# Bias of the second layer: from a TensorE product and a ScalarE copy to one VectorE instruction, for three of four token tiles

## The chip, the cores and the metric

The kernel runs on one core of a Trainium2 chip. The metric is the device time of one execution in microseconds (us). The engines of the core run side by side and wait for one another through semaphores: TensorE (PE; its weight loads are listed apart as PEld), VectorE (DVE), ScalarE (ACT), GpSimd (POOL) and SyncE (SP), which here only issues DMAs.

## What is computed

A gated cross-attention step and a gated feed-forward layer over 512 tokens (2 batches of 256) of width 512. The part that the change touches is the feed-forward layer, with inner width 1792. Its operands are quantised to fp8 in chunks of 128 and back. Cut to that part, the reference is:

```python
Xd  = quant_dequant_fp8(X)                      # X: normalised tokens, 512 x 512
D   = Xd @ W0d.T + bias0                        # first layer, 512 x 1792
D   = gelu(D)                                   # to bf16
Dd  = quant_dequant_fp8(D)                      # per row and chunk of 128
E   = Dd @ W1d.T + bias1                        # second layer, 512 x 512
E   = E.astype(bfloat16)
out = x + tanh(g_ffn) * E
```

quant_dequant_fp8 takes the largest magnitude of each row's chunk of 128, divides by it, rounds to fp8 and multiplies back. Tokens are worked on in four tiles of 128, numbered i = 0 to 3 here.

## The kernel before

Every operand of the two layers is quantised in **groups**, 25 in all (g = 0 to 24): seven for W0, two for the tokens, eight for W1 and last eight for D, two for each token tile (g = 17 and 18 for tile 0, up to 23 and 24 for tile 3; the first has 8 chunks of 128 columns, the second 6). A group goes down a line of engines:

- DVE finds each chunk's largest magnitude (`amax`, L427), floors it (L436), inverts it (L443) and divides (`divide`, L454, into `zz` or `cs`).
- ACT makes a rounded copy `big` (`large`, L640). The difference `tt` = `zz` - `big` (`subtract`) is made by POOL (L327) or by DVE (L464). Groups 22 to 24 are subtracted by DVE alone; of group 21 POOL makes the first unit of four chunks and DVE the second.
- POOL also builds the diagonal scale matrices `diag` (L317), one instruction for each group, in group order.
- PE turns the group round and scales it by pairs of small products with `diag` (`turn`, L795 and L796, 12 or 16 products), and ACT copies the result from PSUM to SBUF (`move`, L658). A unit of four chunks is the grain of these waits: PE starts a unit as soon as its `tt` is there.

PE's order in the second layer is: `turn(g)`, then `second(g - 1)`. `second` (L834) multiplies the D group with W1 into a PSUM bank, `EBANKS[i % 2]`, which the program calls `ebank` for tiles 0 and 2 and `abank` for tiles 1 and 3. Ahead of the first group of each tile stands one more product (L830): a row of constants times the bias row `b1s`, which opens the accumulation, so that the bias is in the bank before the sum. So PE runs turn(18), bias, second(17), turn(19), second(18), turn(20), bias, second(19), turn(21), second(20), turn(22), bias, second(21), turn(23), second(22), turn(24), bias, second(23), second(24).

When a tile's sum is complete (semaphore `f2_done`), ACT evicts the bank to bf16 `eb` in one 128x512 instruction (`second`, L671; two halves for tile 3), which the trace shows under the name `lh`, since `eb` lies in that buffer. DVE then computes `xs` = `eb` * tanh(g) + `xs` (`finish`, L471) for all tiles at the end of its queue, and SP sends the result out. Each engine runs its instructions in the order in which they are written.

Of the kernel before, what the change touches and what calls it, by code (L numbers as in the profile page):

```python
# [5 lines left out]
ALU = mybir.AluOpType  # L6
ACT = mybir.ActivationFunctionType
# [3 lines left out]
BF16 = mybir.dt.bfloat16  # L11
# [4 lines left out]
P = 128  # L16
# [42 lines left out]
def gated_ffn(nc, x, ctx_in, g_xattn, g_ffn, s1, z1, s2, z2, W0, bias0, W1, bias1, out):  # L59
    B, S, H = x.shape  # L60
# [3 lines left out]
    TT = TOK // P  # L64
    TB = S // P
    HC = H // P
    IC = I // P
# [4 lines left out]
    G = len(groups)  # L72
    first_unit = [sum(len(u) for u in units[:g]) for g in range(G + 1)]
    D0 = next(g for g in range(G) if groups[g][0] == "d")
    XG = [g for g in range(G) if groups[g][0] == "x"]
    QW = 2 * UNIT
    INV = 1.0 / (FP8_MAX * FP8_MAX)
# [21 lines left out]
    SECOND_AT = {D0 + 2 * i + 4: i for i in range(TT) if D0 + 2 * i + 4 <= G}  # L99
# [5 lines left out]
    with ExitStack() as ctx:  # L105
        def sb(name, shape, dt):
            return ctx.enter_context(nc.sbuf_tensor(name, shape, dt))

        def sem(name):
            return ctx.enter_context(nc.semaphore(name))  # L110
# [5 lines left out]
        w1s = sb("w1s", [P, HC, I], BF16)  # L116
        b0s = sb("b0s", [1, I], BF16)
        b1s = sb("b1s", [1, H], BF16)
        prow = sb("prow", [1, 6], F32)

        ones = sb("ones", [1, P], F32)
# [2 lines left out]
        scale_row = sb("scale_row", [1, P], BF16)  # L124
# [35 lines left out]
        w1t = sb("w1t", [P, IC, H], F32R)  # L160
        dt_ = sb("dt_", [P, 2, IC, P], F32R)
# [8 lines left out]
        eb = lh[:, 0:2, :].bitcast(BF16)  # L170
# [7 lines left out]
        EBANKS = [ebank[:, :], abank[:, 1, :]]  # L178
# [13 lines left out]
        w0_in = [sem(f"w0_in{n}") for n in range(IC // 2)]  # L192
        w1_in = [sem(f"w1_in{h}") for h in range(HC)]
        bias_in = sem("bias_in")
        par_in = sem("par_in")
        const_ready = sem("const_ready")
        ident_step = sem("ident_step")
# [30 lines left out]
        d_ready = sem("d_ready")  # L228
        f2_done = sem("f2_done")
        e_ready = sem("e_ready")  # L230
        res_ready = sem("res_ready")
        out_sem = sem("out_sem")

# [6 lines left out]
        def ctx_half(n):  # L240

            c = n % 2 * (KC // 2)
            return n // 2, slice(c, c + KC // 2)
# [25 lines left out]
        @block.sync  # L269
        def _(sp):  # L270
            sp.dma_start(w0s[:, 0:2, :], w0_d[:, 0:2, :]).then_inc(w0_in[0], 16)
            for b in range(B):
                sp.dma_start(xs[:, b * TB:(b + 1) * TB, :], x_d[:, b * TB:(b + 1) * TB, :]).then_inc(x_in[b], 16)
            for n, v in enumerate((s1, z1, s2, z2, g_xattn, g_ffn)):
                sp.dma_start(prow[:, n:n + 1], v.rearrange("(a n) -> a n", a=1)).then_inc(par_in, 16)
            for n in range(2 * B):
                b, part = ctx_half(n)
                sp.dma_start(cs[:, b, part], ctx_d[:, b, part]).then_inc(ctx_sem[n], 16)
                if n:
                    sp.dma_start(w0s[:, 2 * n:2 * n + 2, :], w0_d[:, 2 * n:2 * n + 2, :]).then_inc(w0_in[n], 16)  # L280
            for n in range(2 * B, IC // 2):
                sp.dma_start(w0s[:, 2 * n:2 * n + 2, :], w0_d[:, 2 * n:2 * n + 2, :]).then_inc(w0_in[n], 16)
            sp.dma_start(b0s[:, :], bias0.rearrange("(a n) -> a n", a=1)).then_inc(bias_in, 16)
            sp.dma_start(b1s[:, :], bias1.rearrange("(a n) -> a n", a=1)).then_inc(bias_in, 16)
            for h in range(HC):
                sp.dma_start(w1s[:, h, :], w1_d[:, h, :]).then_inc(w1_in[h], 16)
            for i in range(TT - 1):
                sp.wait_ge(res_ready, i + 1)
                sp.dma_start(out_d[:, i, :], xs[:, i, :]).then_inc(out_sem, 16)
            for h, cols in enumerate(HALVES):  # L290
                sp.wait_ge(res_ready, TT + h)
                sp.dma_start(out_d[:, TT - 1, cols], xs[:, TT - 1, cols]).then_inc(out_sem, 16)
            sp.wait_ge(out_sem, 16 * (TT + 1))
# [65 lines left out]
        def _(dve):  # L359
# [11 lines left out]
            def spread(i):  # L371

                return mark(dve.bn_stats(stats[:, i, :], xs[:, i, :]))  # L373
# [41 lines left out]
            def amax(g):  # L415

                kind, k, c0, n = groups[g]
                if kind == "w0":
                    dve.wait_ge(w0_in[k], 16)
                elif kind == "x":  # L420
                    dve.wait_ge(xb_ready, 2 * k + 2)
                elif kind == "w1":
                    dve.wait_ge(w1_in[k], 16)
                else:
                    done = [m for m, (i, c, w) in enumerate(JOBS) if i == k and c < c0 + n][-1] + 1
                    dve.wait_ge(d_ready, done)
                at_amax[g] = mark(dve.tensor_reduce(am[:, g % AMS, 0:n], source(g).rearrange("p (c e) -> p c e", e=P),  # L427
                                                    AX.X, ALU.max, apply_absolute_value=True))
# [29 lines left out]
            def subtract(g):  # L458

                dve.wait_ge(big_ready, g + 1)  # L460
                c = sum(w for _, _, _, w in units[g][:SLICES[g]])
                for _, _, _, w in units[g][SLICES[g]:]:
                    cols = slice(c * P, (c + w) * P)
                    dve.tensor_tensor(tt[:, g % BUFS, cols], ZZ[g % len(ZZ)][:, cols], big[:, g % BUFS, cols],  # L464
                                      ALU.subtract).then_inc(t_dve, 1)
                    c += w

            def finish(i, cols, n):

                dve.wait_ge(e_ready, n)  # L470
                dve.scalar_tensor_tensor(out=xs[:, i, cols], in0=eb[:, i % 2, cols], scalar=th[:, 1:2],  # L471
                                         in1=xs[:, i, cols], op0=ALU.mult, op1=ALU.add).then_inc(res_ready, 1)

# [12 lines left out]
            last = spread(3)  # L486
# [20 lines left out]
            for n in range(9, ROOT_STEPS):  # L507
# [8 lines left out]
                                                    op0=ALU.mult, op1=ALU.mult))  # L516
            dve.wait_ge(dve_step, at_corner)
            dve.scalar_tensor_tensor(out=corner[:, 4:5], in0=corner[:, 2:3], scalar=float(H), in1=corner[:, 3:4],
                                     op0=ALU.mult, op1=ALU.add).then_inc(corner_ready, 1)
# [33 lines left out]
            for i in (2, 3):  # L553
                dve.wait_ge(x1_ready, i + 1)
                last = spread(i)
# [23 lines left out]
            for g in range(XG[1], G):  # L579
                if g + 3 < G:  # L580
                    amax(g + 3)
                if g + 2 < G:
                    invert(g + 2)
                if g + 1 < G:
                    divide(g + 1)
                if g + 3 < G:
                    floor_amax(g + 3)
                if g in ON_DVE:
                    subtract(g)
            for i in range(TT - 1):  # L590
                finish(i, slice(0, H), i + 1)
            for h, cols in enumerate(HALVES):
                finish(TT - 1, cols, TT + h)

        @block.scalar
        def _(act):
# [66 lines left out]
                act.activation(dact[:, i, c * P:(c + w) * P], FBANKS[n % 4][:, 0:w * P], ACT.Gelu,  # L663
                               scale=INV).then_inc(d_ready, 1)

            def second(i, cols):

                act.wait_ge(f2_done, i + 1)
                if i >= 2:
                    act.wait_ge(res_ready, i - 1)  # L670
                act.activation(eb[:, i % 2, cols], EBANKS[i % 2][:, cols], ACT.Copy, scale=INV).then_inc(e_ready, 1)  # L671

            act.wait_ge(const_ready, 1)
            act.activation(warm[:, :], ones[0:1, 0:2], ACT.Gelu)
# [33 lines left out]
            for g in range(XG[1], G + 1):  # L708
                if g >= MOVE_FIRST:
                    move(g - 1)  # L710
                if g + 1 < G:
                    large(g + 1)
                if XG[1] < g < MOVE_FIRST:
                    move(g - 1)
                for n in jobs_at.get(g - 1, ()):
                    gelu(n)
                if g in SECOND_AT:
                    second(SECOND_AT[g], slice(0, H))
            for i in range(len(SECOND_AT), TT - 1):
                second(i, slice(0, H))  # L720
            for cols in HALVES:
                second(TT - 1, cols)

        @block.tensor
        def _(pe):
# [96 lines left out]
            def second(g):  # L822

                _, i, c0, n = groups[g]
                bank = EBANKS[i % 2]
                if c0 == 0:
                    pe.wait_ge(d_ready, len(JOBS))
                    if i >= 2:
                        pe.wait_ge(e_ready, i - 1)
                    pe.matmul(bank, scale_row[:, :], b1s[:, :], start=True, stop=False)  # L830
                for j, (_, _, c1, w) in enumerate(units[g]):
                    pe.wait_ge(op_ready, first_unit[g] + j + 1)
                    for c in range(c1, c1 + w):
                        last = pe.matmul(bank, dt_[:, i % 2, c, :], w1t[:, c, :], start=False, stop=(c == IC - 1))  # L834
                if c0 + n == IC:
                    last.then_inc(f2_done, 1)

# [25 lines left out]
            for g in range(2, G):  # L863
# [7 lines left out]
                if g > D0:  # L871
                    second(g - 1)
            second(G - 1)


# [21 lines left out]
```

## Time and profile before

| | us |
|---|---|
| median of 3 runs | 102.9 (102.71 to 102.99) |
| the profiled execution | 102.66 |
| its span in the profile | 100.9 |

| engine | busy us | share of the span |
|---|---|---|
| PE | 83.8 | 83% |
| DVE | 85.1 | 84% |
| ACT | 73.1 | 72% |
| POOL | 71.9 | 71% |

The span is the stretch that the profiler's instruction records cover; 1.76 us of the profiled execution's time lie around it. Times in the trace are counted from the start of the span. Two neighbouring instructions of an engine overlap a little in the records, since the next one is counted from its start while the last results of the one before are still being written; the pace of an engine is therefore read from start to start.

### The profile page before, as it was taken

Reading aid. Unit: us, or ns where it says so; the run is one execution under the profiler, and the core shown is the slowest. Engines: PE = TensorE matmul, PEld = TensorE weight load, DVE = VectorE, ACT = ScalarE, POOL = GpSimd, SP = SyncE. Lnnn points to the kernel's source line nnn. Section 1 sums busy time; section 2 is a strip of 40 time slices with the busy share of each in tenths; the row PEclk is TensorE's granted clock in tenths of the full one; section 3 lists DMA queues with packets and bytes.
Section 4 is the critical chain, followed back from the end, with each engine's and each line's share of the span. In section 5 each row is a group of like instructions: output and inputs, shape, how many; then the busy total and the mean of one; then the engine's idle time right before and its main releaser. Section 6 shows DMA issues by size and latency. Waiting matters only on the chain.

```text
span 100.9 us, 1807 instructions
## 1 busy us (share of the span) xinstructions
PE 83.8 (83%) x605; PEld 55.1 (55%) x605; DVE 85.1 (84%) x179; ACT 73.1 (72%) x119; POOL 71.9 (71%) x77
## 2 busy tenths in 40 slices
PE   0019989999999954389999989999989999999950
PEld 0014543443666523276876665767567867778730
DVE  0599999999988999999999999999939999990221
ACT  5008989999969768139999699699699497744520
POOL 6145309999999477269999999999999999500000
PEclk9999999999999997555799999999999999999999
DMA  2999999910000000000000000000000000005023
GB/s 54 365 372 320 367 378 386 405 60 6 0 0 0 0 0 0 6 0 0 0 3 0 3 0 6 0 0 0 0 0 10 0 0 0 0 6 208 0 104 104
DMA packets 4857, 7.99 MB, mean 79 GB/s; under 512 B 366, under 2 KB 2415, under 8 KB 4848
## 3 DMA queue, kind: packets, MB, share of 16 engines
q1 hardware_dynamic: 4848, 7.87, 21.9%
q8 instruction: 5, 0.08, 0.3%
q14 instruction: 4, 0.03, 0.1%
HBM read 6.82 MB, written 1.05 MB: 78 GB/s over the span
## 4 chain that ended last, share of the span: by engine, by line
PE 52%; DVE 29%; ACT 8%; issue 5%; DMA 3%; DVEq 0%; SPq 0%; ACTq 0%
PE fbank L818 10%; PE tbank L795 8%; PE ebank L834 7%; PE abank L834 7%; PE tbank L796 7%; PE abank L818 5%; DVE stats L373 5%; DVE sbank L427 5%; DVE zz L454 4%; DMA xs<-in_x 3%; DVE xs L382 3%; ACT cq L601 2%; PE fbank L809 2%; DVE cs L454 2%; ACT big L640 2%
## 5 line engine op out<-in xcount | busy, mean ns | idle before, releaser
L317 POOL TENSOR_SCALAR_AFFINE_SELECT diag<-amf 128x1024 bf16<-128x1024 f32 (+1 forms) x25 | 26.7, 1073 | 7.4 <-DVE amf L436 7.4
L327 POOL TENSOR_TENSOR tt<-zz,big 128x512 f16<-128x512 f32 (+1 forms) x23 | 25.7, 1133 | 6.9 <-ACT big L640 6.8
L795 PE MATMUL tbank<-diag,tt 128*128 128x128 bf16 x166 | 23.4, 231 | 5.8 <-DVE tt L464 3.1
L795 PEld LDWEIGHTS tbank<-diag,tt 128*128 128x128 f16 x166 | 16.8, 103 | 12.6 <-issue 6.3
L796 PE MATMUL tbank<-diag,big 128*128 128x128 bf16 x166 | 23.3, 230 | 0.0
L640 ACT ACTIVATE big<-zz 128x1024 f16<-128x1024 f32 (+1 forms) x15 | 14.8, 990 | 10.3 <-DVE zz L454 10.3
L427 DVE TENSOR_REDUCE sbank<-w0s 128x8 f32<-128x1024 bf16 (+1 forms) x15 | 17.0, 1141 | 5.2 <-DMA w0s<-in_L_ffn_W 3.5
L796 PEld LDWEIGHTS tbank<-diag,big 128*128 128x128 f16 x166 | 17.2, 104 | 0.6 <-issue 0.3
L327 POOL TENSOR_TENSOR tt<-cs,big 128x512 f16<-128x512 f32 (+1 forms) x13 | 14.8, 1155 | 0.0
L640 ACT ACTIVATE big<-cs 128x1024 f16<-128x1024 f32 (+1 forms) x10 | 10.0, 1000 | 2.3 <-DVE cs L454 2.3
L818 PE MATMUL fbank<-w0t,xt 128*128 128x512 f32 x32 | 10.9, 477 | 0.0
L427 DVE TENSOR_REDUCE sbank<-w1s 128x8 f32<-128x1024 bf16 (+1 forms) x8 | 8.6, 1080 | 0.0
L471 DVE SCALAR_TENSOR_TENSOR xs<-lh,th,xs 128x512 f32<-128x512 bf16 (+1 forms) x5 | 3.0, 638 | 6.3 <-ACT lh L671 6.3
L454 DVE SCALAR_TENSOR_TENSOR cs<-w0s,sbank 128x1024 f32<-128x1024 bf16 (+1 forms) x7 | 7.9, 1131 | 0.2
L818 PEld LDWEIGHTS fbank<-w0t,xt 128*128 128x128 f32 x32 | 6.6, 224 | 2.5 <-issue 0.9
L658 ACT ACTIVATE w1t<-tbank 128x512 fp32r<-128x512 f32 (+1 forms) x16 | 7.9, 560 | 0.0
L658 ACT ACTIVATE w0t<-tbank 128x512 fp32r<-128x512 f32 x14 | 7.5, 590 | 0.3 <-PE tbank L796 0.3
L818 PE MATMUL abank<-w0t,xt 128*128 128x512 f32 (+1 forms) x32 | 7.7, 362 | 0.0
L733 PE MATMUL ebank<-cl,ident 128*128 128x512 bf16 x31 | 7.5, 379 | 0.0
L834 PE MATMUL ebank<-w1t,dt_ 128*128 128x512 f32 x28 | 7.5, 406 | 0.0
L464 DVE TENSOR_TENSOR tt<-zz,big 128x512 f16<-128x512 f32 (+1 forms) x7 | 7.1, 1030 | 0.2 <-ACT big L640 0.2
L834 PE MATMUL abank<-w1t,dt_ 128*128 128x512 f32 x28 | 7.2, 403 | 0.0
(106 smaller groups left out, 154.9 us busy)
## 6 DMA issues: line engine op xcount, KB each, us to landing
cs<-in_ctx SPq DMA_DIRECT2D x4, 512.0 KB, 5.9
w0s<-in_L_ffn_W SPq DMA_DIRECT2D x7, 256.0 KB, 7.7
w1s<-in_L_ffn_W SPq DMA_DIRECT2D x4, 448.0 KB, 8.9
xs<-in_x SPq DMA_DIRECT2D x2, 512.0 KB, 4.2
out<-xs SPq DMA_DIRECT2D x3, 256.0 KB, 2.4
out<-xs SPq DMA_DIRECT2D x2, 128.0 KB, 1.8
prow<-in_L_xattn_x_scale SPq DMA_DIRECT2D x2, 0.0 KB
prow<-in_L_xattn_x_zp SPq DMA_DIRECT2D x2, 0.0 KB
```

The costliest lines, as they stand in the source:

```text
L317: pool.affine_select(out=diag[:, g % BUFS, 0:n, :], in_=src, compare_op=ALU.is_equal, fill=0.0, base=0, pattern=[[0, n], [-1, P]], channel ...
L327: pool.tensor_tensor(tt[:, g % BUFS, cols], ZZ[g % len(ZZ)][:, cols], big[:, g % BUFS, cols], ALU.subtract).then_inc(t_pool, 1)
L427: at_amax[g] = mark(dve.tensor_reduce(am[:, g % AMS, 0:n], source(g).rearrange("p (c e) -> p c e", e=P), AX.X, ALU.max, apply_absolute_val ...
L454: dve.scalar_tensor_tensor(out=ZZ[g % len(ZZ)][:, 0:n * P].rearrange("p (c e) -> p c e", e=P), in0=source(g).rearrange("p (c e) -> p c e", ...
L464: dve.tensor_tensor(tt[:, g % BUFS, cols], ZZ[g % len(ZZ)][:, cols], big[:, g % BUFS, cols], ALU.subtract).then_inc(t_dve, 1)
L640: act.activation(big[:, g % BUFS, 0:n], ZZ[g % len(ZZ)][:, 0:n], ACT.Copy, scale=BIG).then_inc(big_ready, 1)
L658: act.activation(dst, src, ACT.Copy).then_inc(op_ready, 1)
L733: pe.matmul(bank, ident[:, :], src, start=True, stop=True)
L795: pe.matmul(dst, tt[:, q, cols], diag[:, q, c0 + c, :], start=True, stop=False)
L796: last = pe.matmul(dst, big[:, q, cols], diag[:, q, c0 + c, :], start=False, stop=True)
L818: last = pe.matmul(bank, xt[:, c, i * P:(i + 1) * P], w0t[:, c, c0 * P:(c0 + w) * P], start=False, stop=(c == HC - 1))
L834: last = pe.matmul(bank, dt_[:, i % 2, c, :], w1t[:, c, :], start=False, stop=(c == IC - 1))
```

## The change

For tiles 0 to 2 the bias product on PE and the eviction on ACT are taken out. DVE gets one `scalar_tensor_tensor` instead: it reads the PSUM bank, scales it, adds the bias from a copy of the row in all 128 partitions (`b1b`, 128x512 bf16), and writes `eb`. The copy is loaded by one more DMA on SP, behind the small bias loads and ahead of the W1 loads. The first product of `second` now opens the accumulation. Tile 3 keeps its bias product and ACT's two halves, with a semaphore of their own.

```diff
@@ sync @@
+            sp.dma_start(b1b[:, :], bias1.rearrange("(a n) -> a n", a=1).broadcast_to((P, H))).then_inc(b1b_in, 16)
@@ vector @@
+            def second(i):
+
+                dve.wait_ge(f2_done, i + 1)
+                dve.wait_ge(b1b_in, 16)
+                if i >= 2:
+                    dve.wait_ge(res_ready, i - 1)
+                dve.scalar_tensor_tensor(out=eb[:, i % 2, :], in0=EBANKS[i % 2], scalar=INV, in1=b1b[:, :],
+                                         op0=ALU.mult, op1=ALU.add).then_inc(e_ready, 1)
...
                 if g in ON_DVE:
                     subtract(g)
+                if g in SECOND_AT:
+                    second(SECOND_AT[g])
             for i in range(TT - 1):
-                finish(i, slice(0, H), i + 1)
+                if D0 + 2 * i + 4 >= G:
+                    second(i)
+                finish(i, slice(0, H), e_ready, i + 1)
             for h, cols in enumerate(HALVES):
-                finish(TT - 1, cols, TT + h)
+                finish(TT - 1, cols, last_ready, h + 1)
@@ scalar @@
-                if g in SECOND_AT:
-                    second(SECOND_AT[g], slice(0, H))
-            for i in range(len(SECOND_AT), TT - 1):
-                second(i, slice(0, H))
             for cols in HALVES:
-                second(TT - 1, cols)
+                second(cols)
@@ tensor @@
-                    pe.matmul(bank, scale_row[:, :], b1s[:, :], start=True, stop=False)
+                    if i == TT - 1:
+                        pe.matmul(bank, scale_row[:, :], b1s[:, :], start=True, stop=False)
...
-                        last = pe.matmul(bank, dt_[:, i % 2, c, :], w1t[:, c, :], start=False, stop=(c == IC - 1))
+                        last = pe.matmul(bank, dt_[:, i % 2, c, :], w1t[:, c, :],
+                                         start=(c == 0 and i < TT - 1), stop=(c == IC - 1))
```

On DVE, the end of the queue before, from subtract(21) on: `zz` 128x512, 1024, 768 and `cs` are the buffers of the divided groups, `big` ACT's copy.

```order
L464 TENSOR_TENSOR tt<-zz,big 128x512
L443 RECIPROCAL sbank<-amf 128x6
L454 SCALAR_TENSOR_TENSOR cs<-w0s,sbank 128x1024
L464 TENSOR_TENSOR tt<-zz,big 128x512
L464 TENSOR_TENSOR tt<-zz,big 128x256
L454 SCALAR_TENSOR_TENSOR cs<-w0s,sbank 128x768
L464 TENSOR_TENSOR tt<-cs,big 128x512 x3
L464 TENSOR_TENSOR tt<-cs,big 128x256
L471 SCALAR_TENSOR_TENSOR xs<-lh,th,xs 128x512 x3
L471 SCALAR_TENSOR_TENSOR xs<-lh,th,xs 128x256 x2
```

The same stretch of DVE's queue in the changed kernel, where line numbers are shifted (L464 is L468, L454 is L458, L471 is L484, and L478 is the new instruction):

```order
L468 TENSOR_TENSOR tt<-zz,big 128x512
L478 SCALAR_TENSOR_TENSOR lh<-ebank,b1b 128x512
L447 RECIPROCAL sbank<-amf 128x6
L458 SCALAR_TENSOR_TENSOR cs<-w0s,sbank 128x1024
L468 TENSOR_TENSOR tt<-zz,big 128x512
L468 TENSOR_TENSOR tt<-zz,big 128x256
L458 SCALAR_TENSOR_TENSOR cs<-w0s,sbank 128x768
L468 TENSOR_TENSOR tt<-cs,big 128x512 x2
L478 SCALAR_TENSOR_TENSOR lh<-abank,b1b 128x512
L468 TENSOR_TENSOR tt<-cs,big 128x512
L468 TENSOR_TENSOR tt<-cs,big 128x256
L484 SCALAR_TENSOR_TENSOR xs<-lh,th,xs 128x512 x2
```

The eviction of tile 0 now stands between subtract(21) and divide(23), that of tile 1 between subtract(23) and subtract(24), and that of tile 2 (behind the rows shown) between the second and the third finish.

On PE, the place of tile 2's bias product before, between the last products of turn(22) into `fbank` and second(21):

```order
L795 MATMUL fbank<-diag,tt 128x128
L796 MATMUL fbank<-diag,big 128x128
L830 MATMUL ebank<-b1s,scale_row 128x512
L834 MATMUL ebank<-w1t,dt_ 128x512 x8
```

The row L830 is gone there in the changed kernel, and in the two places like it for tiles 0 and 1; the products around it keep their order.

## Rows read from the trace of the kernel before

**Rows 1.** Page, part 2, tenths in 40 slices of 2.52 us: granted TensorE clock, DMA share.

```profile
PEclk9999999999999997555799999999999999999999
DMA  2999999910000000000000000000000000005023
```

**Rows 2.** Windows: stretch in us, each engine's busy us (instructions), granted clock, DMA share, GB/s.

```profile
77.30:97.30 20.00, 20.00 (x146) 14.91 (x144) 14.20 (x22) 12.05 (x22) 9.84 (x9) 1.00 0.11 41
```

**Rows 3.** Chain that ended last: start us, us of it, engine, what it writes, line.

```profile
82.80 0.32 PE abank L830
...
97.37 0.39 ACT lh L671
```

**Rows 4.** Timeline of PE: start us, us, engine, line, operation, out<-in, shapes, count.

```profile
80.46 0.22 PE L796 MATMUL tbank<-diag,big 128*128 128x128 bf16 x1
80.48 1.63 PE L834 MATMUL ebank<-w1t,dt_ 128*128 128x512 f32 x6
81.96 0.23 PE L795 MATMUL fbank<-diag,tt 128*128 128x128 bf16 x1
...
82.58 0.22 PE L796 MATMUL fbank<-diag,big 128*128 128x128 bf16 x1
82.73 0.38 PE L830 MATMUL abank<-b1s,scale_row 1*128 1x512 bf16 x1
83.05 2.11 PE L834 MATMUL abank<-w1t,dt_ 128*128 128x512 f32 x8
85.01 0.23 PE L795 MATMUL tbank<-diag,tt 128*128 128x128 bf16 x1
...
87.81 0.22 PE L795 MATMUL fbank<-diag,tt 128*128 128x128 bf16 x1
...
93.84 3.49 PE L834 MATMUL abank<-w1t,dt_ 128*128 128x512 f32 x14
```

**Rows 5.** Timeline of DVE, from subtract(21) to subtract(24).

```profile
81.83 0.96 DVE L464 TENSOR_TENSOR tt<-zz,big 128x512 f16<-128x512 f32 x1
82.72 0.18 DVE L443 RECIPROCAL sbank<-amf 128x6 f32<-128x6 f32 x1
...
83.94 1.25 DVE L464 TENSOR_TENSOR tt<-zz,big 128x512 f16<-128x512 f32 x1
...
85.11 1.31 DVE L464 TENSOR_TENSOR tt<-zz,big 128x256 f16<-128x256 f32 x1
...
87.20 2.22 DVE L464 TENSOR_TENSOR tt<-cs,big 128x512 f16<-128x512 f32 x4
```

**Rows 6.** Timeline of POOL: subtract(20), diag(21), subtract(21), diag(22), diag(23).

```profile
79.41 1.79 POOL L327 TENSOR_TENSOR tt<-zz,big 128x512 f16<-128x512 f32 x2
81.16 1.09 POOL L317 TENSOR_SCALAR_AFFINE_SELECT diag<-amf 128x1024 bf16<-128x1024 f32 x1
82.22 1.61 POOL L327 TENSOR_TENSOR tt<-zz,big 128x512 f16<-128x512 f32 x1
83.78 0.87 POOL L317 TENSOR_SCALAR_AFFINE_SELECT diag<-amf 128x768 bf16<-128x768 f32 x1
...
84.59 1.54 POOL L317 TENSOR_SCALAR_AFFINE_SELECT diag<-amf 128x1024 bf16<-128x1024 f32 x1
```

**Rows 7.** L382 (reads PSUM and SBUF): timeline, durations (ns min/median/max); durations of POOL's L339 beside it.

```profile
19.67 1.41 DVE L382 SCALAR_TENSOR_TENSOR xs<-fbank,att_gain,xs 128x512 f32<-128x512 f32 x2
...
L382 DVE SCALAR_TENSOR_TENSOR xs<-fbank,att_gain,xs x2: 743/748/752, 19.7 to 20.3; 128x512 f32<-128x512 f32 x2
...
L339 POOL TENSOR_TENSOR zz<-w0s,qp x2: 1897/1898/1899, 16.6 to 19.8; 128x1024 f32<-128x1024 bf16 x2
```

**Rows 8.** Timeline of ACT: eviction of tile 0, then large(23).

```profile
83.38 0.62 ACT L671 ACTIVATE lh<-ebank 128x512 bf16<-128x512 f32 x1
84.05 1.06 ACT L640 ACTIVATE big<-cs 128x1024 f16<-128x1024 f32 x1
```

**Rows 9.** Timeline of PE before the clock fell; in brackets its idle time and what ended it.

```profile
37.32 0.22 PE L795 MATMUL tbank<-diag,tt 128*128 128x128 bf16 x1 [1.26 <-POOL tt L327]
```

More of the change, by code:

```diff
@@ L118, in gated_ffn @@
         b1s = sb("b1s", [1, H], BF16)
+        b1b = sb("b1b", [P, H], BF16)
         prow = sb("prow", [1, 6], F32)
@@ L194, in gated_ffn @@
         bias_in = sem("bias_in")
+        b1b_in = sem("b1b_in")
         par_in = sem("par_in")
@@ L230, in gated_ffn @@
         e_ready = sem("e_ready")
+        last_ready = sem("last_ready")
         res_ready = sem("res_ready")
@@ L466, in subtract, with finish @@
                     c += w
-            def finish(i, cols, n):
-                dve.wait_ge(e_ready, n)
+            def second(i):
[5 more added lines that the diff above has]
+                                         op0=ALU.mult, op1=ALU.add).then_inc(e_ready, 1)
+            def finish(i, cols, ready, n):
+                dve.wait_ge(ready, n)
                 dve.scalar_tensor_tensor(out=xs[:, i, cols], in0=eb[:, i % 2, cols], scalar=th[:, 1:2],
@@ L664, in gelu, with second @@
                                scale=INV).then_inc(d_ready, 1)
[L666 to L671, printed above, removed]
+            def second(cols):
+                act.wait_ge(f2_done, TT)
+                act.wait_ge(res_ready, TT - 2)
+                act.activation(eb[:, (TT - 1) % 2, cols], EBANKS[(TT - 1) % 2][:, cols], ACT.Copy,
+                               scale=INV).then_inc(last_ready, 1)
             act.wait_ge(const_ready, 1)
```

## The prediction

> **What bounds the kernel now.** I first read the windows over the part that the change touches. From 77.3 to 97.3 us PE is busy for all of its 20.00 us at a granted clock of 1.00 (the 2.4 GHz level), while DVE has 14.20 and ACT 12.05 [rows 2]. The share of the whole span, where DVE stands a point above PE, says nothing about this stretch. A full row alone could hide waits, because product ends are modelled, so the chain of waits comes next: it runs through PE here, with the bias product on it for 0.32 us, and leaves PE only at 97.37 for ACT's first half of tile 3 [rows 3]. There are four bias products in it, one for each token tile; the row of the second stands for all, and the fourth stays in the changed kernel. So whatever goes from PE before 97.37 moves the end, unless a feeder of PE (POOL's or DVE's subtraction, ACT's copies) is then late. The timelines of DVE, POOL and ACT are read for that.
>
> **PE's side, a gain.** What does one bias product cost? I compare two stretches of PE from the last product of a turn to the first of the next turn [rows 4]. Without a bias: 80.46 to 81.96, 1.50 us for six second-layer products. With one: 82.58 to 85.01, 2.43 us for eight. One more product costs (3.49 - 2.11) / 6 = 0.23 us, from the fourteen and the eight in a row. Eight without a bias would then take 1.50 + 2 x 0.23 = 1.96, and the product is worth 2.43 - 1.96 = 0.47. That is the upper end. The bias starts 0.15 us after the turn's last product, where a second-layer product with no bias starts 0.02 after it; the bias carries the wait for GELU's end (and, for tile 2, the wait for the bank's release), and that wait passes to the first product of `second`. If it keeps costing 0.13, the gain is 0.34, which I take, since the wait is kept in the code. The lower end is the chain's 0.32 less the same 0.13: 0.19. Three products are removed: 3 x 0.34 = 1.02 us (0.57 to 1.41).
>
> The Trainium skill (TensorE: Matmul & The Clock Gate, section "Wait — 56ns, not 53.3ns?") gives N / 2.4 GHz + 2.5 ns from start to start at the high clock, by which a product of 512 columns is estimated at 0.216 us and three at 0.65, for a time of 102.25; the row's 0.32 is larger.
>
> **ACT's side, nothing.** Three evictions of about 0.62 us go. Behind that of tile 0 stands large(23), which starts at 84.05 [rows 8]; but it needs divide(23) of DVE, whose successor starts at 83.94, so it waited for DVE as long as for ACT [rows 5]. No copy of PE's operands gets earlier by it.
>
> **DVE's side, the cost.** The new instruction is not in this trace. Its nearest kin is L382: the same operation, 128x512, one input in PSUM and one in SBUF, 0.75 us each and 1.41 for two, so one place in the queue costs 1.41 - 0.75 = 0.66 us [rows 7]. From below I bound it at ACT's 0.62 for the same data. The upper bound is found from its effect, below.
>
> Tile 0's eviction comes where the reciprocal started at 82.72. Its own wait, the end of second(18), is over: turn(20) started behind it at 81.96. Everything behind it in DVE's queue (reciprocal, divide(23), subtract(22), divide(24), subtract(23)) is 0.66 later, so subtract(22) is issued at 83.94 + 0.66 = 84.60 instead of 83.94. PE waits for subtract(22) in turn(22). But its 1.25 us were mostly a wait: POOL's diag(22) ran until 83.78 + 0.87 = 84.65, and the subtraction ended 0.54 later, at 85.19. The same 0.54 stands between the end of diag(21) at 82.25 and that of subtract(21) at 82.79. Meanwhile diag(23), issued at 84.59, took 1.54 and ended at 86.13, 0.94 behind subtract(22)'s first unit, and the second unit (256 columns, issued at 85.11) ended at 86.42, 0.29 behind diag(23) [rows 5, 6]. So a DVE subtraction and a POOL `diag` exclude one another and take turns.
>
> The Trainium skill (SBUF — State Buffer, section "Who interferes with whom") has this as a rule: a VectorE instruction with two SBUF inputs and a GpSimd instruction that reads SBUF exclude one another, and whichever issues first keeps the shared ports for its whole length; one with a single SBUF input does not contend. By that order alone subtract(22), at 84.60, would fall behind diag(23), at 84.59, which is the late case below.
>
> Now the hundredths decide. **Late case:** diag(23) starts at 84.59 before the subtraction is there, and runs undisturbed (1.09, as diag(21)) to 85.68. The first unit ends at 85.68 + 0.54 = 86.22. diag(24) (768 columns, 0.87, of which 0.15 overlap as with diag(23): 0.94 against 1.09) ends at 86.94, and the second unit 0.29 later at 87.23, against 86.42 before. PE can then start the second unit of turn(22) at about 87.28 (I take 0.05 for the semaphore; it changes no case). Before, PE started it at 87.81 [rows 4]; with two bias products gone it wants it at 87.81 - 0.68 = 87.13 and waits 0.15. Net: 1.02 - 0.15 = 0.87. **Early case:** the subtraction is in line when diag(22) ends at 84.65; then all of DVE and POOL is as before, 86.42 is well ahead of 87.13, and the gain is the full 1.02. I take the late case as the likelier, since POOL is 0.01 ahead and the new instruction brings two waits of its own. Any issue between 84.6 and 85.6 gives the same end, so an eviction of up to about 1.6 us would cost no more than one of 0.66. In the late case the sum also hangs little on the price of the product: with 0.47 PE waits 0.41 and the net is 1.00, with 0.19 it does not wait and the net is 0.57.
>
> The other feeders: POOL's part of group 20 ends at 81.20, PE wants turn(20)'s second unit not before 81.96 - 0.34. POOL's part of group 21 ends at 83.83, and PE wants turn(21) at 85.01 - 0.68 = 84.33 [rows 4, 6]. The second eviction stands behind subtract(23) and delays subtract(24), which ended at 87.20 + 2.22 = 89.42 [rows 5]; with 0.81 from the late case and 0.66 it ends near 90.9, and PE's last block of second-layer products, right behind turn(24), starts at 93.84 [rows 4]. The third comes when DVE only waits for tile 2's sum, 4 us ahead of the end. These two cost nothing while that cover of about 2 us holds.
>
> **The new DMA.** 128 KB ahead of the W1 loads. The queues are idle from slice 10 on [rows 1], long before 77 us, and nothing that stands ahead of it in SP's queue moves. Nothing for it.
>
> **The rivals.**
> - *The product was free:* PE overlaps it with weight loads in a way that the starts hide, or the passed-on wait takes all of it. Then 102.9 stays. The two stretches of rows 4 speak against it, with 0.47 between them, and so does the chain's 0.32.
> - *The eviction excludes POOL as well.* It would wait for subtract(21) on POOL, which ends at 83.83, and end 0.61 later, at 84.44, about 1 us later than without. divide(23) and subtract(22) slip by 1.65 in all, the latter to 85.59, inside a diag(23) that now ends near 86.2. By the same turns the second unit ends at 87.74, and PE waits 0.66 of the 1.02: 102.54. Against it: both L382 ran while POOL was in its second L339, which reads SBUF as well. That L339 took as long as the first, which had no such neighbour (1.90 both), and the two L382 took 0.75 each [rows 7].
> - *Slower: the clock.* The granted clock fell in slice 16, to five tenths (the 1.2 GHz level) in slices 17 to 19, after PE had sat idle for 1.26 us before 37.32 [rows 1, 9]. Turn(22) now has a wait on PE in a stretch where 20 us had none. If that wait reaches the size of the one before 37.32 and the clock falls, the 9.5 us of products from 87.8 to 97.3 take up to twice as long: 102.03 + 9.5 = 111.5 at most. Against it: the wait worked out is 0.15, 0.41 at its upper end.
>
> **How the numbers follow.** The profiled execution took 102.66; minus 0.87 it is 101.79. The median of the runs is 0.24 above it, and the gain is counted from that: 102.9 - 0.87 = 102.03, rounded to 102.0. Late case 0.52 (101.9 to 102.33 by its bounds), early case 0.28 (101.88, from 101.49 to 102.33), free product 0.11 (102.9), eviction against POOL 0.05 (102.54), clock 0.04. The range 101.5 to 102.5 takes in both main cases with their bounds, and a little for the runs' own spread of 0.14 to either side. A measurement of this kernel tells 0.3%, 0.31 us, from no change. Faster: 0.80 of the two cases less 0.02 for the runs' spread, and 0.03 of the POOL rival: 0.81. Same: 0.10 of the free product, 0.02 of the POOL rival and those 0.02: 0.14. Slower: the clock, 0.04, and 0.01 of the free product with an eviction that is waited for: 0.05.
>
> **What would show it.** Right: L830 only once in the trace, PE's stretch from turn to turn with eight products near 2.1 us, DVE's new instruction near 0.75 us, subtract(22)'s second unit ending near 87.2 (late) or 86.4 (early), and the end of PE 0.9 to 1.0 us earlier with an unchanged tail of 3.5 us behind it. Wrong: a stretch still near 2.4 (free product), POOL's subtract(21) longer or the eviction far above 0.75 (ports), a wait on PE in turn(22) above 0.5 us, or a granted clock below 1.00 between 77 us and the end.

## The result and the profile after

The changed kernel takes 101.33 us (median of 4 runs, 101.18 to 101.58) beside 102.94 (102.71 to 103.28) for the kernel before: a ratio of 0.985, interval 0.982 to 0.988. Two later comparisons of the same kernel gave 0.9863 (0.983 to 0.9895) and 0.9877 (0.985 to 0.9903), that is 1.3 to 1.6 us off 102.9 in all three. Forecast were 102.0 and at best 101.5: the direction and the place were right, the gain was larger: 1.31 us between the two profiled executions, where I had counted 0.87. Single executions of these kernels come up to 3.6 us late (the latest one that was profiled, 105.64 us, had lost 2.2 us at 7 us, waiting for a load); the ratios leave them out, and in such a profile I read only what lies behind 70 us.

The profiled execution took 101.35, 1.31 less than that of before. First the page of the changed kernel, its busy times, its granted clock, and by engine the chain of waits that ended last, as shares of the whole span:

```profile
PE 81.5 (82%) x599; PEld 54.2 (54%) x602; DVE 86.7 (87%) x182; ACT 71.5 (72%) x116; POOL 71.9 (72%) x77
...
PEclk9999999999999999555999999999999999999997
...
POOL 32%; PE 23%; DVE 21%; issue 11%; ACT 5%; DMA 4%; SPq 0%; DVEq 0%; POOLq 0%; ACTq 0%
```

POOL leads that chain where PE led it before (52%), but POOL's part lies ahead of the second layer: from 74.6 us on to PE's end the chain is PE's in both kernels. The window over the second layer, up to PE's end, answers to [rows 2]; its columns are the same:

```profile
77.30:96.06 18.76, 18.76 (x145) 14.59 (x142) 15.81 (x25) 10.55 (x19) 10.15 (x10) 1.00 0.12 44
```

PE enters the second layer at 77.3 as before (the last product of turn(18) starts at 77.28, before at 77.19) and needs 18.76 us for it, still without a pause that the window shows and at a granted clock of 1.00. ACT's first half of tile 3 starts at 96.11 instead of 97.37 [rows 3], and the tail behind it is unchanged (1.29 us to DVE's last end, before 1.30). So all of the 1.3 us lies here. PE's timeline, the second and the third of the three stretches from a turn's last product to the next turn's first, answers to [rows 4]:

```profile
82.19 0.22 PE L809 MATMUL fbank<-diag,big 128*128 128x128 bf16 x1
82.22 2.09 PE L848 MATMUL abank<-w1t,dt_ 128*128 128x512 f32 x8
84.22 0.22 PE L808 MATMUL tbank<-diag,tt 128*128 128x128 bf16 x1
...
87.19 0.22 PE L809 MATMUL fbank<-diag,big 128*128 128x128 bf16 x1
87.22 2.09 PE L848 MATMUL ebank<-w1t,dt_ 128*128 128x512 f32 x8
89.14 0.23 PE L808 MATMUL tbank<-diag,tt 128*128 128x128 bf16 x1
```

They are 2.03 and 1.95 us long; the first, from 77.28 to 79.22, is 1.94. Before, all three were 2.42 or 2.43. The gains are 0.48, 0.40 and 0.48, together 1.36 us. The second is short by 0.08. POOL's timeline below shows the likely reason: POOL ends its part of subtract(21) at 82.51 + 1.61 = 84.12, and PE starts turn(21) 0.10 later. In six more profiles without the bias product PE starts turn(21) 0.09 to 0.11 behind POOL's end, and this stretch is 2.00 to 2.04; in the one where POOL was 0.16 ahead it is 1.97.

DVE's timeline (with the eviction L478) and POOL's, around subtract(22); they answer to [rows 5, 6]:

```profile
82.13 0.95 DVE L468 TENSOR_TENSOR tt<-zz,big 128x512 f16<-128x512 f32 x1
83.01 0.68 DVE L478 SCALAR_TENSOR_TENSOR lh<-ebank,b1b 128x512 bf16<-128x512 f32 x1
83.61 0.18 DVE L447 RECIPROCAL sbank<-amf 128x6 f32<-128x6 f32 x1
...
84.83 0.67 DVE L468 TENSOR_TENSOR tt<-zz,big 128x512 f16<-128x512 f32 x1
...
85.43 1.30 DVE L468 TENSOR_TENSOR tt<-zz,big 128x256 f16<-128x256 f32 x1
```

```profile
82.51 1.61 POOL L331 TENSOR_TENSOR tt<-zz,big 128x512 f16<-128x512 f32 x1
84.06 0.87 POOL L321 TENSOR_SCALAR_AFFINE_SELECT diag<-amf 128x768 bf16<-128x768 f32 x1
...
84.88 1.58 POOL L321 TENSOR_SCALAR_AFFINE_SELECT diag<-amf 128x1024 bf16<-128x1024 f32 x1
```

The eviction lasts 0.68 and takes a place of 83.61 - 83.01 = 0.60 in the queue. subtract(22) is issued at 84.83, 0.05 ahead of diag(23), and runs undisturbed in 0.67; diag(23) waits for it. This is the early case of the prediction, not the late one. In two more profiles of this kernel subtract(22) is ahead by 0.07 and 0.06 (84.57 and 84.64; 84.69 and 84.75).

### The profile page after: what moved, and what is told of

It reads as the page before. It is cut to its first block, busy times and chain, and to the rows that moved or that the text cites. A ratio compares the mean times of both kernels' runs of the same rounds, so it can differ in the third digit from the quotient of the medians.

```text
span 99.6 us, 1803 instructions
## 1 busy us (share of the span) xinstructions
PE 81.5 (82%) x599; PEld 54.2 (54%) x602; DVE 86.7 (87%) x182; ACT 71.5 (72%) x116; POOL 71.9 (72%) x77
## 4 chain that ended last, share of the span: by engine, by line
POOL 32%; PE 23%; DVE 21%; issue 11%; ACT 5%; DMA 4%; SPq 0%; DVEq 0%; POOLq 0%; ACTq 0%
POOL tt L331 21%; POOL diag L321 11%; PE abank L848 7%; PE ebank L848 7%; DVE stats L377 5%; DMA xs<-in_x 4%; DVE xs L386 3%; PE tbank L808 3%; DVE sbank L431 2%; ACT cq L618 2%; PE tbank L809 2%; DVE cs L458 2%; ACT xb L646 2%; DVE zz L458 1%; PE fbank L808 1%
## 5 line engine op out<-in xcount | busy, mean ns | idle before, releaser
L808 PE MATMUL tbank<-diag,tt 128*128 128x128 bf16 x166 | 22.9, 228 | 6.9 <-DVE tt L468 3.1
L809 PE MATMUL tbank<-diag,big 128*128 128x128 bf16 x166 | 22.8, 228 | 0.0
L831 PE MATMUL fbank<-w0t,xt 128*128 128x512 f32 x32 | 10.4, 460 | 0.0
L458 DVE SCALAR_TENSOR_TENSOR cs<-w0s,sbank 128x1024 f32<-128x1024 bf16 (+1 forms) x7 | 7.9, 1131 | 0.2
L468 DVE TENSOR_TENSOR tt<-zz,big 128x512 f16<-128x512 f32 (+1 forms) x7 | 6.8, 977 | 0.0
L458 DVE SCALAR_TENSOR_TENSOR zz<-w0s,sbank 128x1024 f32<-128x1024 bf16 (+1 forms) x6 | 6.7, 1117 | 0.0
```

The source lines that it names most:

```text
L458: dve.scalar_tensor_tensor(out=ZZ[g % len(ZZ)][:, 0:n * P].rearrange("p (c e) -> p c e", e=P), in0=source(g).rearrange("p (c e) -> p c e", ...
L808: pe.matmul(dst, tt[:, q, cols], diag[:, q, c0 + c, :], start=True, stop=False)
L809: last = pe.matmul(dst, big[:, q, cols], diag[:, q, c0 + c, :], start=False, stop=True)
L831: last = pe.matmul(bank, xt[:, c, i * P:(i + 1) * P], w0t[:, c, c0 * P:(c0 + w) * P], start=False, stop=(c == HC - 1))
```

## The experiments

**The product alone.** The kernel before, with

```diff
-                    pe.matmul(bank, scale_row[:, :], b1s[:, :], start=True, stop=False)
+                    if i == TT - 1:
+                        pe.matmul(bank, scale_row[:, :], b1s[:, :], start=True, stop=False)
```

with the first product of `second` opening the sum of those tiles, as in the changed kernel, and nothing else moved. Three tiles are left without their bias.

> The kernel before without the bias product of tiles 0 to 2; ACT still evicts, DVE has no new work. It leaves the bias out for three of four tiles. Theory (the product alone, worth 0.45 each on PE, is the whole gain): three products give 1.35 us, so 1.3 to 1.4 us less than the kernel before, near 101.6, and eight second-layer products from turn to turn in about 1.95 us. Rival A (the product is worth 0.34 as predicted, the rest of the gain is ACT's relief): 1.0 us less, near 101.9, stretch 2.1.

101.3 us, ratio 0.9874 (0.985 to 0.9898): 1.3 us less, the whole gain of the change. PE's timeline of this kernel, second stretch:

```profile
82.46 0.22 PE L796 MATMUL fbank<-diag,big 128*128 128x128 bf16 x1
82.49 2.09 PE L835 MATMUL abank<-w1t,dt_ 128*128 128x512 f32 x8
84.46 0.22 PE L795 MATMUL tbank<-diag,tt 128*128 128x128 bf16 x1
```

The three stretches are 1.94, 2.00 and 1.96, not the 2.1 of rival A. The theory stands, rival A falls: without the product the gain is there, with ACT loaded as before.

**The evictions alone.** The changed kernel with the product back for every tile, where it opens the sum again:

```diff
-                    if i == TT - 1:
-                        pe.matmul(bank, scale_row[:, :], b1s[:, :], start=True, stop=False)
+                    pe.matmul(bank, scale_row[:, :], b1s[:, :], start=True, stop=False)
```

> The changed kernel with the bias product kept for all four tiles, so DVE's evictions and ACT's relief are alone (the bias goes in twice for tiles 0 to 2). Theory: nothing moves on PE's path, within 0.15 us of the kernel before, 102.9; stretch with product 2.43. Rival A (ACT's relief gives part of the gain): 0.3 to 0.6 us less. Rival B (the evictions cost time that the gain on PE hides): 0.2 to 0.5 us more.

102.87 us, ratio 1.0015 (0.9995 to 1.0035). The stretches are 2.42 each, as before; the second one:

```profile
82.51 0.22 PE L809 MATMUL fbank<-diag,big 128*128 128x128 bf16 x1
82.66 0.38 PE L843 MATMUL abank<-b1s,scale_row 1*128 1x512 bf16 x1
82.98 2.11 PE L847 MATMUL abank<-w1t,dt_ 128*128 128x512 f32 x8
84.93 0.23 PE L808 MATMUL tbank<-diag,tt 128*128 128x128 bf16 x1
```

Moving three evictions from ACT to DVE neither gives nor costs anything that can be told. The interval by itself would leave rival B up to 0.36 us; the trace does not, since from turn(18)'s last product to PE's end it takes 20.14 us (77.12 to 97.26), as before (77.19 to 97.33). Rivals A and B both fall.

**Is the 0.15 us ahead of the product its wait?** The kernel before, with the wait for GELU's end only where it can still be open:

```diff
                 if c0 == 0:
-                    pe.wait_ge(d_ready, len(JOBS))
+                    if i == 0:
+                        pe.wait_ge(d_ready, len(JOBS))
```

> The kernel before with the wait for the end of GELU only ahead of tile 0's bias product (it is met for good by then); tile 1's product then carries no wait at all. Theory (the 0.15 us ahead of the bias product belongs to the product, a change of operands, not to the wait): it still starts 0.15 after the turn's last product, stretch 2.43. Prediction's step (the wait costs 0.13): tile 1's product starts 0.02 to 0.06 after the turn's last one and its stretch falls to about 2.3.

The one execution of this kernel (105.64 us) does not answer by its time; the stretch of tile 1 does, at a granted clock of 1.00:

```profile
85.61 0.22 PE L796 MATMUL fbank<-diag,big 128*128 128x128 bf16 x1
85.76 0.38 PE L831 MATMUL abank<-b1s,scale_row 1*128 1x512 bf16 x1
86.07 2.12 PE L835 MATMUL abank<-w1t,dt_ 128*128 128x512 f32 x8
88.04 0.23 PE L795 MATMUL tbank<-diag,tt 128*128 128x128 bf16 x1
```

With no wait on it the product still starts 0.15 behind the turn's last one, and the stretch is still 2.43. The gap belongs to the product; why, no run shows. In the changed kernel the first second-layer product carries the wait, and starts 0.03 behind the turn (82.19 to 82.22, in the profile after). The prediction's 0.13 for a wait that is passed on is refuted from both sides.

**The load alone.** The kernel before with the broadcast DMA added and unread (its buffer and semaphore, and a wait for it at the end of SP's queue, are left out here):

```diff
+            sp.dma_start(b1b[:, :], bias1.rearrange("(a n) -> a n", a=1).broadcast_to((P, H))).then_inc(b1b_in, 16)
             for h in range(HC):
```

> The kernel before with the broadcast load of the bias added on SP's queue and nothing that reads it. Theory: no effect, within 0.15 us of the kernel before. Rival C (the part of the gain that the stretch from 77 us on does not show, some 0.2 us, comes from an earlier or calmer start that the load or the shifted queue brings): 0.2 to 0.3 us less.

102.81 us, ratio 1.0013 (0.9987 to 1.0038). No effect; rival C falls.

**The changed kernel again**, beside the next three:

> The changed kernel once more, with more rounds beside the kernel before on one chip. Theory: 1.35 us less than the kernel before (the three stretches of PE), a ratio near 0.987; if the first comparison's 1.6 holds, 0.2 us of it lies ahead of 77 us and the ratio is near 0.985.

101.26 us, ratio 0.9863 (0.983 to 0.9895), stretches 1.94, 2.03 and 1.97. The interval holds both the 1.35 of the trace and the first comparison's 1.6; no second source of gain has to be looked for.

**A small delay on DVE.** Behind tile 0's eviction, writing to a scratch tile:

```diff
                     second(SECOND_AT[g])
+                    if SECOND_AT[g] == 0:
+                        dve.tensor_scalar(junk[:, :], rstd[:, :], rs[:, 0:1], None, ALU.mult)
```

> The changed kernel with one tiny instruction (128x4) behind tile 0's eviction on DVE, some 0.1 us of delay. In the changed kernel subtract(22) was issued at 84.83 and POOL's diag(23) at 84.88. Theory (the prediction's turns: whoever comes first runs whole): DVE now comes second, the second unit of subtract(22) ends near 87.5 instead of 86.73, PE waits about 0.55 us in turn(22), time 0.5 us more than the changed kernel, near 101.9. Rival D (delays of DVE reach PE one for one, behind a slack of 0.24): no change, 101.4.

101.99 us, ratio 0.993 (0.9906 to 0.9955), so 0.7 us of the gain is lost. The tiny instruction took 0.54 us and delayed DVE by 0.45, not by 0.1, so this run tests a delay like the next one's. Its DVE, POOL (diag(24) behind the subtraction) and PE, with PE's idle time in brackets:

```profile
85.38 1.24 DVE L469 TENSOR_TENSOR tt<-zz,big 128x512 f16<-128x512 f32 x1
...
86.54 1.07 DVE L469 TENSOR_TENSOR tt<-zz,big 128x256 f16<-128x256 f32 x1
```

```profile
86.03 1.31 POOL L322 TENSOR_SCALAR_AFFINE_SELECT diag<-amf 128x768 bf16<-128x768 f32 x1
```

```profile
87.10 0.22 PE L812 MATMUL fbank<-diag,big 128*128 128x128 bf16 x1
87.67 0.23 PE L811 MATMUL fbank<-diag,tt 128*128 128x128 bf16 x1 [0.35 <-DVE tt L469]
```

The turns are those of the prediction's late case: the first unit ends at 86.62, diag(24) at 87.34 (0.72 behind it), the second unit at 87.61 (0.27 behind that), and PE starts 0.06 later. From 87.10 to 87.67 PE loses 0.51 against its pace of 0.06; the time's other 0.2 is within the interval.

**Twice the eviction, and four times.** Tile 0's eviction is first done once (shown) or three times (`range(3 ...)`) into a scratch tile:

```diff
+                for _ in range(1 if i == 0 else 0):
+                    dve.scalar_tensor_tensor(out=junk[:, _, :], in0=EBANKS[i % 2], scalar=INV, in1=b1b[:, :],
+                                             op0=ALU.mult, op1=ALU.add)
```

> The changed kernel with tile 0's eviction done twice (once into a scratch tile), 0.60 us of delay on DVE. Theory: same end as with the tiny delay, since subtract(22) falls behind diag(23) either way: second unit near 87.5, PE waits about 0.55, 0.5 us more than the changed kernel. Rival D: 0.36 us of wait, and clearly more than with the tiny delay.

> The changed kernel with tile 0's eviction done four times, 1.8 us of delay on DVE. Theory: subtract(22) is issued near 86.6, when only diag(24) is left, and runs to about 87.7; PE waits about 0.7, so only 0.2 more than with 0.60 us of delay, near 102.05. Rival D: 1.5 us of wait, near 102.9.

Twice: 102.03 us, ratio 0.9932 (0.9905 to 0.9959), the same as with the small delay. subtract(22)'s second unit on DVE and the product of turn(22) on PE that waited for it:

```profile
86.97 1.07 DVE L469 TENSOR_TENSOR tt<-zz,big 128x256 f16<-128x256 f32 x1
```

```profile
88.10 0.23 PE L812 MATMUL fbank<-diag,tt 128*128 128x128 bf16 x1 [0.34 <-DVE tt L469]
```

The product before that one started at 87.55, so PE lost 0.49. Between 0.45 and 0.60 of delay the loss is flat, as turns want it, and rival D (0.2 and 0.36) falls.

Four times: 102.41 us, ratio 0.9966 (0.9949 to 0.9984), about half-way between the theory's 102.05 and rival D's 102.9. Its DVE, PE and ACT:

```profile
86.41 1.05 DVE L469 TENSOR_TENSOR tt<-zz,big 128x512 f16<-128x512 f32 x2
```

```profile
87.22 0.22 PE L812 MATMUL fbank<-diag,tt 128*128 128x128 bf16 x1 [0.72 <-POOL diag L322]
...
88.21 0.47 PE L852 MATMUL ebank<-w1t,dt_ 128*128 128x512 f32 x1 [0.16 <-ACT dt_ L679]
```

```profile
86.52 1.06 ACT L661 ACTIVATE big<-cs 128x1024 f16<-128x1024 f32 x1 [2.94 <-DVE cs L459]
87.48 1.07 ACT L679 ACTIVATE dt_<-tbank 128x512 fp32r<-128x512 f32 x2
```

PE sat idle for 0.72 ahead of turn(22), as I worked out (the row names POOL's `diag` as the last release; subtract(22)'s first unit, begun at 86.41, is the later one). Measured as above, against PE's pace, that is 0.87: from turn(21)'s last product to turn(22)'s first it takes 2.38 instead of 1.51. The rest came through ACT: large(23) waited 2.94 us for the late divide(23), and move(21), queued behind it, kept second(21) until 88.21, another 0.35 us. That second path is missing in my model. At which delay it sets in, between 0.60 and 1.8 us, was not tried.

**Tile 3 alike, and the bias added ahead.** Two kernels without any bias product. In the first DVE evicts tile 3's halves too:

```diff
+            second(TT - 1)
             for h, cols in enumerate(HALVES):
                 finish(TT - 1, cols, last_ready, h + 1)
```

> The changed kernel with tile 3 treated alike: no bias product at all, and DVE evicts tile 3's two halves with the bias and then finishes them. Theory: PE ends another 0.45 us earlier; behind it DVE does two halves of eviction and two of finish in a row, some 1.7 us to the last one's end, where ACT and DVE together took 1.3 (97.40 - 96.08), so 0.05 us less to 0.1 more than the changed kernel, no difference that can be told. Rival E (a quarter of the products' gain comes with each): 0.4 us less.

101.59 us (101.0 to 103.32), ratio 0.9839 (0.9787 to 0.989), too wide an interval to tell it from the changed kernel. The tail of DVE:

```profile
95.51 0.76 DVE L479 SCALAR_TENSOR_TENSOR lh<-abank,b1b 128x256 bf16<-128x256 f32 x2 [2.48 <-PE abank L840]
96.18 0.87 DVE L486 SCALAR_TENSOR_TENSOR xs<-lh,th,xs 128x256 f32<-128x256 bf16 x2
```

From the eviction's start to the last finish it takes 1.54 us, where ACT and DVE together took 1.29 (96.11 to 97.40). So half of the fourth product's 0.46 goes back in the tail, where the two engines had shared the work. From turn(18)'s last product to DVE's last end the trace has 19.94 us, against 20.14 in a changed kernel (the second repeat, below): 0.2 us of gain that these runs can't confirm.

In the second, the bias goes into the token tile ahead of time and one instruction takes each sum from PSUM to the result:

```diff
+            def pre(i):
+                dve.wait_ge(b1b_in, 16)
+                at_pre[i] = mark(dve.scalar_tensor_tensor(out=xs[:, i, :], in0=b1b[:, :], scalar=th[:, 1:2],
+                                                          in1=xs[:, i, :], op0=ALU.mult, op1=ALU.add))
...
+                if g == D0 + 2:
+                    pre(0)
+                    pre(1)
...
+                    finish(SECOND_AT[g], slice(0, H))
```

> No bias product at all; DVE adds tanh(g) * bias to the token tiles ahead of time (tiles 0 and 1 in its idle gap near 73.5 us, tiles 2 and 3 behind its last subtraction), and each tile's sum then goes from PSUM into the result by one instruction. The rounding of the layer's output to bf16 is left out; ACT has no eviction at all. Theory: 0.45 us from the fourth product and about 0.4 from ACT's half in the tail, so 0.85 less than the changed kernel, near 100.5, if subtract(22) keeps its place ahead of diag(23); 0.5 more if it loses it. Rival F (the two early instructions delay DVE, and PE with it): no gain over the changed kernel.

101.4 us, ratio 0.9861 (0.9812 to 0.9911): nothing beyond the changed kernel, as rival F has it. Its DVE, its POOL (diag(18), both units of subtract(18), POOL's part of subtract(19)) and its PE:

```profile
73.29 2.05 DVE L478 SCALAR_TENSOR_TENSOR xs<-b1b,th,xs 128x512 f32<-128x512 bf16 x2
```

```profile
73.49 1.32 POOL L322 TENSOR_SCALAR_AFFINE_SELECT diag<-amf 128x768 bf16<-128x768 f32 x1
74.78 2.23 POOL L332 TENSOR_TENSOR tt<-cs,big 128x512 f16<-128x512 f32 x2
...
78.01 1.60 POOL L332 TENSOR_TENSOR tt<-cs,big 128x512 f16<-128x512 f32 x1
```

```profile
79.72 0.22 PE L802 MATMUL tbank<-diag,tt 128*128 128x128 bf16 x1 [0.36 <-issue]
```

POOL in the changed kernel (the second repeat, below):

```profile
73.52 0.87 POOL L321 TENSOR_SCALAR_AFFINE_SELECT diag<-amf 128x768 bf16<-128x768 f32 x1
74.35 1.80 POOL L331 TENSOR_TENSOR tt<-cs,big 128x512 f16<-128x512 f32 x2
```

The two additions took 2.05 us in the gap (1.40 for the other two, at 91.08, with POOL done), and POOL lost as well: diag(18) took 1.32 instead of 0.87 and subtract(18) 2.23 instead of 1.80. POOL had no idle time behind that in which to catch up. Its part of subtract(19) ended at 79.61 and PE started turn(19) 0.11 later; its part of subtract(21) ended at 84.82 and PE started turn(21) 0.10 later. PE's stretches were 2.48, 2.24 and 1.96: 0.75 of the 0.85 us were lost. So it was through POOL, not through DVE's own delay, that PE was late.

With the second addition moved to where DVE has room, behind subtract(23) (the edit against the kernel with two, whose `pre(1)` in the gap goes):

```diff
                 if g in SECOND_AT:
+                    if SECOND_AT[g]:
+                        pre(SECOND_AT[g])
                     finish(SECOND_AT[g], slice(0, H))
```

> The changed kernel beside the next one on the same chip: 1.35 to 1.55 us less than the kernel before, near 101.3.

> As the kernel with the bias added ahead of time, but only tile 0's addition stands in DVE's idle gap near 73.5 us; tile 1's is moved behind subtract(23), ahead of its own finish, where DVE has some 2 us to spare. The rounding of the layer's output to bf16 is left out. Theory (two additions overfilled the gap of 1.5 us: DVE came back 0.75 late and PE lost it in turn(19) and turn(21)): one addition fits, the stretches of PE are 1.95, 2.0 and 1.95 again, and the 0.85 us that the kernel with two had lost come back: near 100.45. Rival G (any early addition costs as much as it gives, since it excludes POOL): 101.3 again.

The changed kernel took 101.33 again (ratio 0.9877, 0.985 to 0.9903), and this one 101.64 (100.94 to 105.21), ratio 0.9892 (0.985 to 0.9934). Its stretches were 2.05, 2.24 and 1.97. The addition in the gap, and POOL's diag(18) and its part of subtract(21):

```profile
74.75 0.78 DVE L478 SCALAR_TENSOR_TENSOR xs<-b1b,th,xs 128x512 f32<-128x512 bf16 x1
```

```profile
74.93 1.33 POOL L322 TENSOR_SCALAR_AFFINE_SELECT diag<-amf 128x768 bf16<-128x768 f32 x1
...
84.23 1.61 POOL L332 TENSOR_TENSOR tt<-zz,big 128x512 f16<-128x512 f32 x1
```

DVE had room for one addition, but diag(18) ended only 0.73 behind it, 1.33 us long instead of 0.87. POOL's part of subtract(21) ended 7.15 us behind turn(18)'s last product (78.69), against 6.86 in the changed kernel beside it, and PE lost 0.30 in the first two stretches. So the theory of an overfilled gap falls. What rival G names, an addition that excludes POOL, is what the trace shows, but here it costs less than it gives: the way from turn(18)'s last product to DVE's last end is 19.54 us (78.69 to 98.23), against 20.14 (77.12 to 97.26). The times do not confirm this. The profiled execution (102.34) was 1.4 us behind the changed kernel's already at 69 us, ahead of the addition, and a version that beats the changed kernel is not shown.

## Why the prediction was wrong

- **What bounds: right.** PE's path through the second layer, and an unchanged tail behind it. The window says it for both kernels, and the product alone gives the whole gain.
- **The price of the product: the step that failed.** Its upper end, 0.47 from the two stretches, was the measured value (0.48, 0.40, 0.48; 0.48, 0.43, 0.47 with the product alone; POOL was late for the middle one). I took 0.34, on the thought that 0.13 of the gap ahead of the product was a wait that the next product would inherit. The run with no wait on it shows the same gap. Three products are 1.36 instead of 1.02. By itself that would have moved the forecast little: in the late case, at 0.47, the net was 1.00 instead of 0.87, since PE would have waited for the rest. It took the next point as well.
- **The turns of DVE and POOL: right as a mechanism, wrong in who comes first.** I put the eviction's place at L382's 0.66 and subtract(22) 0.01 behind diag(23). The place was 0.60, so subtract(22) came 0.05 ahead, and the 0.15 (at this price of the product 0.41) that PE would have waited fell away. I had decided between the cases by 0.01 us, finer than a place taken from another instruction allows. The delayed kernels show the late case's price: about 0.5 us of wait on PE and 0.7 us of time. The early case was in the prediction with a chance of 0.28, and its upper end of 1.41 in the range to within 0.01.
- **The other feeders: one was nearer than I said.** I gave POOL's part of group 21 half a microsecond to spare, with the price of 0.34, from the one profile of before, where POOL ended it 6.64 us behind turn(18)'s last product. In the kernel before with one wait less it ends 6.82 behind, with the load alone 6.86, in the three profiles of the changed kernel 6.84 to 6.86, so this lateness does not come from the change. With it and the price of 0.47 nothing is left: in the changed kernel PE starts turn(21) 0.10 behind POOL's end; in the repeated runs of it (83.86 and 83.96; 83.98 and 84.08) too. That took 0.08 of the second product.
- **ACT's relief and the load: nothing, as said**: the evictions moved without the gain on PE, and the load alone, changed nothing. ACT's relief by itself, with no eviction on DVE, was not run. The cover of tile 1's and 2's evictions held.
- **The rivals** of a free product and of an eviction that excludes POOL did not come (POOL's subtract(21) kept its 1.61 beside the eviction), nor the clock's: it was 1.00 from 77.3 us to PE's end.
- **The range** ended at 101.5 and the first time was 101.33. The stretches give 102.94 - 1.36 = 101.58; the rest is within the interval of that comparison, and the later two lie on either side of the stretches' value. I had let the bounds of the product end the range and left nothing for the measurement on the low side.

## What to carry to other kernels

Price a small instruction by the whole stretch around it, from the same landmark to the same landmark, in a place with it and a place without it; splitting that difference into the instruction and "its wait" needs a run, not a guess. Where two engines exclude one another, a few hundredths can decide which of two outcomes comes, and the loss is a step, not a slope: here 0.45 us of delay cost as much as 0.60. It is worth placing the instruction that has to win well ahead of its rival. And as the bound engine gets faster, list how far each feeder is ahead of it at the new pace; here the second product already met POOL. An instruction put into an idle gap of one engine has to be checked against the other that it excludes: the gap on DVE was none on POOL.

## What the runs showed of the hardware

- A product of one row, 128x512 in bf16, between turns in 128-column products and second-layer products in f32 costs 0.46 to 0.48 us of PE's path where no feeder is late (0.44 in one profile), more than its own 0.32 from start to start. It starts 0.15 us behind the turn, wait or no wait, where a second-layer product starts 0.02 or 0.03 behind it, and the eight products behind it take 1.95 to 1.97 instead of 1.92.
- A wait that is already met costs a product nothing here: 0.03 us from the turn's last product to one that carries two.
- A VectorE eviction of 128x512 from PSUM to bf16, with a bf16 operand from SBUF, lasts 0.68 us (0.60 in the queue), less than the 0.75 of the same operation with f32 in SBUF and an f32 result.
- A VectorE `scalar_tensor_tensor` of 128x512 with both operands in SBUF and a POOL `diag` take turns like subtraction and `diag`: diag(18), issued 0.18 behind an addition of 0.78, ended 0.73 behind it and took 1.33 instead of 0.87.
- A VectorE instruction of 128x4 right behind that eviction took 0.54 us; an instruction of the same form elsewhere takes 0.22. Why was not tried.
